# Feed-forward stage of a fused attention and feed-forward layer: second layer norm spread between matmul phases, mixed inputs double-buffered

### What does this kernel compute?

```python
x = x + attn(layernorm(x))          # windowed attention over 64 tokens, 16 heads, then @ W_cproj
x = x + ffn(layernorm(x))

def ffn(x):                          # x is (B, T, 1024)
    x_prev = concatenate([zeros, x[:, :-1]], axis=1)
    xr = mu_r * x + (1 - mu_r) * x_prev
    xk = mu_k * x + (1 - mu_k) * x_prev
    r = sigmoid(xr @ W_r.T)
    k_act = square(relu(xk @ W_k.T))
    return r * (k_act @ W_v.T)
```

### What does the change do?

The second layer norm of tiles 1 to 5 moves between the attention tiles 13 to 17, and that of tiles 6 to 17 between the matmul phases. Its load goes from SyncE's queue to GpSimd's, its sum of squares is taken in two halves into a PSUM bank. `s_xr`, `s_xk` and `s_kact` get two buffers, `s_rtok` room for four tiles, the difference of the mix a buffer of its own. All of R runs before all of V, the mix of the next chunk is emitted before V, and the waits of K and R name the buffer's last user in place of everything emitted so far.

```diff
-    def emit_ln(xti, lnt, wv, ws, apply_extra=None, sqout=None):
+    def emit_ln(xti, lnt, wv, ws, apply_extra=None, sqout=None, sq2=False):
...
+        if sq2:
+            P.emit("scalar", (lambda xti=xti: (lambda e: e.activation(
+                out=PS[7][:, 0:512], in_=xti[:, 0:512], func=AF.Square,
+                accum_out=s_lncol[:, 8:9])))(),
+                waits=ws, inc="ss")
+            P.emit("scalar", (lambda xti=xti: (lambda e: e.activation(
+                out=PS[7][:, 0:512], in_=xti[:, 512:1024], func=AF.Square,
+                accum_out=s_lncol[:, 9:10])))(),
+                inc="ss")
...
+        if sq2:
+            P.emit("vector", lambda e: e.scalar_tensor_tensor(
+                out=s_lncol[:, 1:2], in0=s_lncol[:, 8:9], scalar=1.0,
+                in1=s_lncol[:, 9:10], op0=ALU.mult, op1=ALU.add),
+                waits={"ss": P.now("ss")}, inc="sv")
...
-    for b in range(1, NTB):
-        if b not in p4a_done_set:
-            emit_p4a(b)
...
     def emit_p4b(b):
...
-        P.emit("sync", (lambda ring=ring, b=b: (lambda e: e.dma_start(
+        P.emit("gpsimd", (lambda ring=ring, b=b: (lambda e: e.dma_start(
             out=s_x2[ring][:, :], in_=d_x2.ap()[128 * (b - 1):128 * (b - 1) + 128, :])))(),
-            waits=wvx, inc="dxr", amt=16)
...
+            waits=wvx, inc="dx2", amt=16)
...
-        wt = {"sv": P.now("sv"), "ss": P.now("ss")}
+        wt = {"sv": max(ln2_done[b], yfm_evac.get(b - 1, 0)), "ss": p3_ss}
...
+    tailb = [b for b in range(1, NTB) if b not in p4a_done_set]
+    for i, b in enumerate(tailb):
+        emit_p4a(b)
+        emit_p4b(i + 1)
...
+    def emit_mix(fc):
...
+        wv = {"sv": yfm_evac[b_hi], "ld": ld_wvT,
+              "st": max(k_used.get(fc - 2, 0), r_used.get(fc - 2, 0))}
...
+    def emit_kph(fc):
+        fp = fc % 2
         for fb in range(8):
             bank = 2 + fb % 2
-            wt = {"sv": sv_mix, "ss": max(kact_sv.get(fb - 2, 0), P.now("ss")), "ld": ld_w["W_kT"]}
+            wt = {"sv": sv_mix_f[fc],
+                  "ss": kact_sv.get((fc, fb - 2), kact_sv.get((fc - 1, fb + 6), 0)),
+                  "ld": ld_w["W_kT"]}
...
+    def emit_rph(fc):
+        fp = fc % 2
+        for tl in range(4):
+            for eh in range(2):
+                bank = 2 * (tl % 2) + eh
+                wt = {"sv": sv_mix_f[fc],
+                      "ss": max(rs4_ss.get((fc, tl - 2), rs4_ss.get((fc - 1, tl + 2), 0)),
+                                ss_kact_f[fc] if tl % 2 == 1 else 0),
+                      "ld": ld_w["W_rT"]}
...
+    def emit_kvph(fc):
+        fp = fc % 2
         for tl in range(4):
             bglob = 2 + 4 * fc + tl
             ring = tl % 2
...
             wvx = {"ds": spill_cnt[bglob - 1], "sv": P.now("sv"),
                    "do_": P.now("do_")}
...
-                wt = {"sv": max(sv_kact, kv_v.get((fc, tl - 1), 0)), "ss": max(ss_r, ss_kact), "ld": ld_wvT}
+                wt = {"sv": max(sv_kact_f[fc], kv_v.get((fc, tl - 1), kv_v.get((fc - 1, 3), 0))),
+                      "ss": max(rs4_ss[(fc, tl)], ss_kact_f[fc]), "ld": ld_wvT}
...
+    p4b_grp((6,)); emit_mix(0)
+    p4b_grp((7,)); emit_kph(0)
+    p4b_grp((8,)); emit_rph(0)
+    p4b_grp((9,)); emit_mix(1)
+    emit_kvph(0)
+    p4b_grp((10,)); emit_kph(1)
+    p4b_grp((11,)); emit_rph(1)
+    p4b_grp((12, 13)); emit_mix(2)
+    emit_kvph(1)
+    p4b_grp((14,)); emit_kph(2)
+    p4b_grp((15,)); emit_rph(2)
+    p4b_grp((16, 17)); emit_mix(3)
+    emit_kvph(2)
+    emit_kph(3)
+    emit_rph(3)
+    emit_kvph(3)
```

More of the change, by code:

```diff
@@ L99, in build_nc @@
     s_zsum = s_zrec
-    s_lncol = sbuf("s_lncol", [128, 8], F32)
+    s_lncol = sbuf("s_lncol", [128, 12], F32)
     s_cst = sbuf("s_cst", [128, 2], F32)
@@ L113, in build_nc @@
             ["ld", "dx", "dxb", "dz", "de", "de2", "de3", "de4", "dr", "dxr", "dxrb",
-             "ds", "dl", "do_", "dV", "dV2", "sv", "ss", "st"]}
+             "dx2", "ds", "dl", "do_", "dV", "dV2", "sv", "ss", "st"]}
     P = Plan()
@@ L174, in build_nc @@
     sv_p0 = P.now("sv")
-    def emit_ln(xti, lnt, wv, ws, apply_extra=None, sqout=None):
+    def emit_ln(xti, lnt, wv, ws, apply_extra=None, sqout=None, sq2=False):
         P.emit("vector", (lambda xti=xti: (lambda e: e.reduce_sum(s_lncol[:, 0:1], xti[:, :], axis=AXX)))(),
                waits=wv, inc="sv")
-        P.emit("scalar", (lambda xti=xti, sqout=sqout: (lambda e: e.activation(out=sqout[:, :], in_=xti[:, :], func=AF.Square,
-                                                                  accum_out=s_lncol[:, 1:2])))(),
-               waits=ws, inc="ss")
+        if sq2:
[7 more added lines that the diff above has]
+                inc="ss")
+        else:
+            P.emit("scalar", (lambda xti=xti, sqout=sqout: (lambda e: e.activation(out=sqout[:, :], in_=xti[:, :], func=AF.Square,
+                                                                      accum_out=s_lncol[:, 1:2])))(),
+                   waits=ws, inc="ss")
         P.emit("scalar", lambda e: e.activation(out=s_lncol[:, 2:3], in_=s_lncol[:, 0:1], func=AF.Copy, scale=C1),
                waits={"sv": P.now("sv")}, inc="ss")
+        if sq2:
[3 more added lines that the diff above has]
+                waits={"ss": P.now("ss")}, inc="sv")
         P.emit("vector", lambda e: e.tensor_scalar(out=s_lncol[:, 3:4], in0=s_lncol[:, 1:2],
@@ L677, in build_nc @@
     ctxB.close()
-    for b in range(1, NTB):
-        if b not in p4a_done_set:
-            emit_p4a(b)
-    p4a_sv, p4a_ss, p4a_st = P.now("sv"), P.now("ss"), P.now("st")
-    p4_dr, p4_ds = P.now("dr"), P.now("ds")
     ln2_done = {}
-    s_sqD = [None]
+    p4b_done = set()
     def emit_p4b(b):
+        p4b_done.add(b)
         ring = b % 2
         wvx = {"ds": spill_cnt[b], "sv": ln2_done.get(b - 2, 0), "ss": p2_ss}
-        P.emit("sync", (lambda ring=ring, b=b: (lambda e: e.dma_start(
+        P.emit("gpsimd", (lambda ring=ring, b=b: (lambda e: e.dma_start(
             out=s_x2[ring][:, :], in_=d_x2.ap()[128 * (b - 1):128 * (b - 1) + 128, :])))(),
-            waits=wvx, inc="dxr", amt=16)
-        dxr_b = P.now("dxr")
-        ln2_done[b] = emit_ln(s_x2[ring], s_ytok2[ring], {"dxr": dxr_b, "sv": P.now("sv")},
-                              {"dxr": dxr_b}, {"st": ytok_used.get(b - 1, 0)}, sqout=s_sqD[0])
-        wt = {"sv": P.now("sv"), "ss": P.now("ss")}
+            waits=wvx, inc="dx2", amt=16)
+        dxr_b = P.now("dx2")
+        ln2_done[b] = emit_ln(s_x2[ring], s_ytok2[ring], {"dx2": dxr_b, "sv": P.now("sv")},
+                              {"dx2": dxr_b}, {"st": ytok_used.get(b - 1, 0)}, sq2=True)
+        wt = {"sv": max(ln2_done[b], yfm_evac.get(b - 1, 0)), "ss": p3_ss}
         for cb in range(8):
@@ L706, in emit_p4b @@
         yfm_evac[b] = P.now("sv")
+    tailb = [b for b in range(1, NTB) if b not in p4a_done_set]
+    for i, b in enumerate(tailb):
+        emit_p4a(b)
+        emit_p4b(i + 1)
+    p4a_sv, p4a_ss, p4a_st = P.now("sv"), P.now("ss"), P.now("st")
+    p4_dr, p4_ds = P.now("dr"), P.now("ds")
     ctxC.close()
     ctxD = contextlib.ExitStack()
[L711 to L715, removed]
+    s_xr2 = [sbuf_in(ctxD, f"s_xr{i}", [128, 4096], BF16) for i in range(2)]
+    s_xk2 = [sbuf_in(ctxD, f"s_xk{i}", [128, 4096], BF16) for i in range(2)]
+    s_kact2 = [sbuf_in(ctxD, f"s_kact{i}", [128, 4096], BF16) for i in range(2)]
+    s_rtok4 = sbuf_in(ctxD, "s_rtok4", [128, 4096], BF16)
+    s_tmp2 = sbuf_in(ctxD, "s_tmp2", [128, 512], BF16)
     s_ffn = sbuf_in(ctxD, "s_ffn", [128, 512], BF16)
@@ L718, in build_nc @@
     s_x2r0 = sbuf_in(ctxD, "s_x2r0", [128, C], F32)
-    s_sqD[0] = sbuf_in(ctxD, "s_sqD", [128, C], F32)
     s_x2r = [s_x2r0, s_x2r0]
     kact_sv = {}
-    first5 = True
-    rt_used = {}
+    rs4_ss = {}
     kv_v = {}
-    rt_prev = [0]
-    for fc in range(4):
+    sv_mix_f, ss_kact_f, sv_kact_f = {}, {}, {}
+    k_used, r_used, kv_used = {}, {}, {}
+    first_guard = merge_w({"ss": p4a_ss, "dr": p4_dr, "ds": p4_ds,
+                           "sv": p4a_sv, "st": p4a_st}, p3_de)
+    def emit_mix(fc):
@@ L728, in build_nc @@
         gc0 = 256 + 512 * fc
         b_hi = (gc0 + 511) // 128
[L730 to L735, removed]
+        fp = fc % 2
+        wv = {"sv": yfm_evac[b_hi], "ld": ld_wvT,
+              "st": max(k_used.get(fc - 2, 0), r_used.get(fc - 2, 0))}
+        if fc < 2:
+            wv = merge_w(wv, first_guard)
@@ L736, in build_nc @@
         for cb in range(8):
             P.emit("vector", (lambda cb=cb, gc0=gc0: (lambda e: e.tensor_sub(
-                s_tmp[:, 0:512], s_lnfm[:, cb * 2304 + gc0: cb * 2304 + gc0 + 512],
+                s_tmp2[:, 0:512], s_lnfm[:, cb * 2304 + gc0: cb * 2304 + gc0 + 512],
                 s_lnfm[:, cb * 2304 + gc0 - 1: cb * 2304 + gc0 + 511])))(),
                 waits=wv if cb == 0 else None, inc="sv")
-            P.emit("vector", (lambda cb=cb, gc0=gc0: (lambda e: e.scalar_tensor_tensor(
```

(65 more changed lines are left out.)

### What does the profiler show before the change?

One profiled execution on the slowest core, in us unless ns is written; L12 is line 12 of the kernel. 1 busy time (PEld: TensorE's weight loads), 2 busy tenths in 40 slices (PEclk: granted clock), 3 DMA queues, 4 the chain that ended last, 5 costly groups with the idle time before them and its releaser, 6 DMA issues.

```text
span 3462.7 us, 21862 instructions; the slowest of 8 cores (3454.3 to 3462.7 us)
## 1 busy us (share of the span) xinstructions
PE 1700.8 (49%) x4568; PEld 470.2 (14%) x4568; DVE 914.5 (26%) x2635; ACT 956.7 (28%) x1306; POOL 8.3 (0%) x15
## 2 busy tenths in 40 slices
PE   0055444444443544355655355555644736637457
PEld 0011111111111111111111121212210101101011
DVE  0022333343334333533222412121122030130301
ACT  0003545345453545443322512120001011010110
POOL 0000000000000000000000000000000000000000
PEclk9998555555565555555555555555555555555555
DMA  7500000000001000031011011111110010100101
GB/s 116 105 21 10 19 9 10 3 19 19 9 9 22 9 10 3 3 61 31 25 38 35 13 41 33 34 39 46 49 43 12 25 42 7 55 18 25 43 6 43
DMA packets 133861, 100.42 MB, mean 29 GB/s; under 512 B 110304, under 2 KB 111472, under 8 KB 133744
## 3 DMA queue, kind: packets, MB, share of 16 engines
q1 hardware_dynamic: 126784, 87.80, 9.3%
q0 software_dynamic: 6960, 11.24, 2.2%
HBM read 74.86 MB, written 35.40 MB: 32 GB/s over the span
## 4 chain that ended last, share of the span: by engine, by line
PE 39%; ACT 21%; issue 20%; DVE 13%; DMA 5%; DVEq 1%; ACTq 0%; SPq 0%
ACT s_actT L423 10%; ACT s_actT L413 6%; PE ps L655 5%; PE ps L755 4%; PE ps L801 4%; PE ps L780 4%; PE ps L268 4%; DMA Ebuf<-s_zero 4%; PE ps L436 3%; DVE s_eh L477 2%; DVE s_argT L402 2%; PE ps L287 2%; PE ps L591 2%; PE ps L587 2%; PE ps L613 2%
## 5 line engine op out<-in xcount | busy, mean ns | idle before, releaser
L436 PE MATMUL ps<-s_actT,s_bd 128*32 128x512 bf16 (+1 forms) x1280 | 460.1, 507 | 622.4 <-ACT s_actT L423 445.0
L423 ACT ACTIVATE s_actT<-s_argT,s_pcols 128x512 bf16<-128x512 bf16 (+1 forms) x640 | 368.2, 646 | 25.3 <-DVE s_argT L402 13.3
L413 ACT ACTIVATE s_actT<-s_argT,s_bdmgc 128x2048 bf16<-128x2048 bf16 x128 | 256.2, 2002 | 191.3 <-DVE s_argT L402 180.9
L423 ACT ACT_TABLE_LOAD x36 | 46.2, 1283 | 858.7 <-DVE s_argT L402 858.6
L436 PEld LDWEIGHTS ps<-s_actT,s_bd 128*32 128x32 bf16 x1280 | 125.1, 119 | 941.4 <-issue 927.2
L755 PE MATMUL ps<-s_xk,s_wkT 128*128 128x512 bf16 x256 | 149.6, 584 | 159.1 <-DVE s_xk L745 77.2
L402 DVE TENSOR_TENSOR s_argT<-s_dD 128x512 bf16<-128x512 bf16 (+1 forms) x640 | 203.3, 379 | 78.4 <-ACT s_actT L423 60.2
L402 DVE TENSOR_TENSOR s_argT<-s_dS 128x512 bf16<-128x512 bf16 (+1 forms) x640 | 203.2, 380 | 62.4 <-ACT s_actT L423 47.7
L655 PE MATMUL ps<-s_wcp,s_atok 128*128 128x512 bf16 x272 | 158.9, 584 | 57.6 <-DVE s_atok L633 19.5
L806 DVE TENSOR_TENSOR s_ffn<-ps,s_rtok 128x512 bf16<-128x512 f32 x32 | 22.1, 691 | 599.2 <-PE ps L801 599.2
L780 PE MATMUL ps<-s_wrT,s_xr 128*128 128x512 bf16 x256 | 149.5, 584 | 56.9 <-ACT s_rtok L785 13.3
(11 more groups left out here) (101 smaller groups left out, 1250.9 us busy)
## 6 DMA issues: line engine op xcount, KB each, us to landing
s_wbt<-Ebuf SPq DMA_DIRECT2D x17, 764.0 KB, 4.9
Ebuf<-s_zero SPq DMA_DIRECT2D x16, 544.0 KB
X2buf<-s_xrel SPq DMA_DIRECT2D x17, 512.0 KB, 2.6
s_x<-X2buf SPq DMA_DIRECT2D x17, 512.0 KB, 3.8
s_xt<-xs SPq DMA_DIRECT2D x33, 256.0 KB, 3.9
s_xrel<-xs SPq DMA_DIRECT2D x33, 256.0 KB, 4.0
s_x2r<-X2buf SPq DMA_DIRECT2D x16, 512.0 KB, 3.7
out<-s_x2r SPq DMA_DIRECT2D x16, 512.0 KB, 2.6
```

Source lines behind the costliest of these rows:

```text
L413: P.emit("scalar", (lambda half=half: (lambda e: e.activation(out=s_actT[:, 2048 * half:2048 * half + 2048], in_=s_argT[:, 2048 * half:204 ...
L423: P.emit("scalar", (lambda slot=slot, W=W, bias=bias: (lambda e: e.activation(out=s_act[slot][:, 0:W], in_=s_arg[slot][:, 0:W], func=AF.Ge ...
L436: (lambda e: e.matmul(PS[bank][32 * q:32 * q + 32, 0:W], s_bd32[:, pi * 128 + v * 32: pi * 128 + v * 32 + 32], s_act[slot][:, 0:W], start= ...
```

### How fast was the old version?

| what | value |
|---|---|
| time, median of 3 (lowest to highest) | 3463.39 us (3462.76 to 3464.44) |
| the profiled execution's own time | 3464.56 us |
| span in its profile, slowest core | 3462.7 us |
| PE busy | 1700.8 us (49%) |
| DVE busy | 914.5 us (26%) |
| ACT busy | 956.7 us (28%) |
| POOL busy | 8.3 us (0%) |
| the chain that ended last | PE 39%; ACT 21%; issue 20%; DVE 13%; DMA 5% |
| granted TensorE clock, 2685 to 2800 us | 0.50 |

### What was expected?

The prediction took TensorE, with the waits its in-order stream meets, to bound the last stage. Gains of 44 + 18 + 6 + 4 + 3 = 75 us, less 3 us, gave 3391 us, range 3362 to 3422 us.

### Faster or slower?

The edit saved 2.7% of the run time.

The changed kernel takes 3369.14 us (median of 8; 3368.14 to 3371.21), the kernel before 3463.76 us in the same runs: a ratio of 0.9729, 95% interval 0.9718 to 0.9739, 94.6 us less.

The account below looks back on a forecast made before the run.

Parts of the forecast that it names:

- K wait: K passes: each waits 48.5 us in all for the previous pass's relu and square; about 44 us go, each chunk's last staying.
- The forecast's 0.74 us: Last stage, K, R and V: each of 256 matmuls costs about 0.74 us from start to start.
- the two workings that it gave: For 0.74 us a matmul: 7.44 us per K pass; (159.1 - 77.2 - 48.5) us of idle over 256 plus 0.584 us.
- Mix beside V: Mix beside V's matmuls for three chunks: V's tile 1 starts about 13 us late, 3 x 6 = 18 us won.
- R and V: R and V: sigmoid waits of 13.3 and 16.1 us go, V's new waits cost about 1.9 us x 12; 6 us won.
- The second layer norm: Second layer norm tiles: 4 us won standing alone between phases, 3 us more for five moved between attention tiles.
- 10 us each: Second layer norm tiles alone between phases: each estimated at 10 us, against 10.3 us before.
- The strongest way to a slower kernel: Loads on GpSimd's queue late in all 17 tiles: some 9 us more a tile, 150 us against 75, thus 3535 us.
- The 3 us taken off for table loads and chain ends: Last stage: 3 us subtracted from the summed 75 us gain for table loads and chain ends.

### Why was the prediction right, and where its sizes were off?

The kernel went from 3463.76 to 3369.14 us because TensorE, which runs the last stage at an unchanged clock of 0.50 and 584 ns a matmul, waits less in its in-order stream. The largest cause, about half of the gain, is one wait: a K pass (eight matmuls into one PSUM bank) used to wait for the relu and square of the pass just before it, although the passes use two banks by turns and its own bank had been read out one pass earlier. Put back alone in the changed kernel, this wait cost 45.6 us; taken away alone in the kernel before (for passes 2 to 7 of 8), it won 35.3 us.

The forecast summed what TensorE would wait less in each part of the stage, and the range held the measured time. The mechanism was right in each part. The sizes were not luck in the sense of errors that cancel: all but K's came out larger than forecast, so the time lies near the fast end of the range.

Point by point (an LN tile is the second layer norm of one token tile; its transposes on TensorE wait for the whole chain on VectorE and ScalarE):

- **K wait, forecast 44 us.** Right: K's idle without the mix fell by 43.7 us. The step was 1.57 us at seven passes in four chunks. The remainder was right by luck: of the 48.5 us that K waited for its own square the forecast kept about 4 us as a wait of each chunk's last pass, but no such wait is left in K's or R's row; what stays is the 0.15 us from one matmul to the next, at 28 passes. (With it a matmul costs 0.73 us from start to start. The forecast's 0.74 us is near that, though the two workings that it gave do not lead there: 7.44 us over eight is 0.93 us, and its idle sum gives 0.71 us. No term rests on it.)
- **Mix beside V, forecast 18 us.** The mechanism was right, the size 5.2 us too small. The forecast had V's second tile 13 us late in three chunks; it was 11.8 us late on average (13.7 to 14.1 us of wait against the 2.0 us of V's other tiles), the first chunk's mix cost 18.5 us where the old one had cost 19.3 us, and 23.2 us were won. With the mix emitted after V the kernel was 21.4 us slower. With the load of `s_x2r` freed from the mix the wait fell by 3.2 us a chunk and the kernel took 3360.51 us, so both parts named, VectorE's work and the load behind it, are there.
- **R and V, forecast 6 us.** 10.0 us. The forecast counted the sigmoid waits that go (13.3 and 16.1 us) and V's new wait of about 1.9 us (2.02 us measured), but not the 7.2 us that R's first pass of each chunk had waited for the last square of K: it had this wait stay. In R's row it is gone; in three chunks an LN tile stands there now and carries it (6.5 us of wait against 5.6 us behind another LN tile), and in the fourth R follows K at once. Against that, some 4 us of the sigmoid waits were the 0.15 us spacing at 24 passes, which stays.
- **The second layer norm, forecast 4 us for the twelve tiles between the phases and 3 us for the five between attention tiles.** This is the term most mis-sized: 14.6 us were won, 3.9 us at the five and some 11 us at the twelve. The step that failed was "10 us each" for a tile that stands between phases: idle and busy together are (123.2 + 35.9) / 17 = 9.4 us a tile after, against (137.8 + 35.9) / 17 = 10.2 us before. The 10.3 us that the forecast started from were an average over unequal tiles: before, the first tile of each of the four blocks, whose load came late, stopped TensorE for 11.4 to 12.7 us and the others for about 5.5 us. Those four loads held the chain's first sum up for 19.5 us; after, no load does. About 5 us net of that were given back. The longer chain itself costs little (5.61 against 5.45 us of wait behind another LN tile); the price is the place, since a tile right behind K, R or V waits 6.4 to 7.0 us: its chain starts behind that phase's last work on ScalarE or VectorE. The forecast set the gain and this price nearly equal.
- **What holds the loads off the path is the queue, not the spreading.** With the load back on SyncE's queue, all else as changed, the kernel took 3406.17 us, 37.0 us more: seven loads, behind stores that wait for VectorE, came 5.0 us late each. With tiles 6 to 17 in blocks of four again and the load still on GpSimd's queue it took 3364.49 us, no slower. The Trainium skill, "DMA: Bandwidth & Descriptors", section "Issuing engines are not separate DMA queues", says that starting transfers from several engines saves only the sequencer's time for starting them. For the transfer itself the traces agree (3.7 us on SyncE's queue, 4.0 us on GpSimd's). The 37 us are not a slower transfer: the seven loads start late, behind an earlier instruction of SyncE's stream, a store, that waits for VectorE's semaphore.
- **The strongest way to a slower kernel**, late loads on GpSimd's queue in all 17 tiles, did not come about: the first sum's idle time is 1.7 us in all, none of it put down to a load. (The terms given for it, 150 us against 75, add up to 3538 us and not 3535 us.)
- **The 3 us taken off for table loads and chain ends** did not show: in the stage ScalarE loads a table eight times before and eight times after, at 1283 ns each, and where a chain ends later, the 14.6 us of the second layer norm already hold it.

The three parts undone one by one cost 45.6, 37.0 and 21.4 us, together more than the 94.6 us won. The queue's 37 us are in part the price that the new order would have had without it, since seven loads would come late where four did before.

### What carries over to other kernels?

A wait on "everything emitted so far" on the consumer's engine turns a double-buffered loop into a single-buffered one; name the buffer's last user, and look for it in the row where the matmul's idle time is released by its own evacuation (here 48.5 us of K's idle, released by K's own square). Before spreading small dependent chains between large phases, ask whether the engine's in-order stream can pass them: here it couldn't, and only the loads gained. A prefetch belongs on a queue whose earlier instructions do not wait for the work that it is to overlap.

### What did the runs show of the hardware that was not expected?

A load of 512 KB issued by GpSimd landed after 4.0 us (3.9 to 4.2 us for 17 of them), as fast as from SyncE's queue (3.7 us) to within 0.3 us, and the 0.53 us that GpSimd spends on issuing one cost nothing, since it had no other work there. Nothing else was unexpected: a K phase without pauses stayed at the granted clock of 0.50, as the one with pauses had.
